# Embedding loads by pairs of chunks, a biased exponential per head, a projection per unit and a split per tile in a four-layer network

### Which function is being tuned?

```python
z = einsum('bnd,hd->bnh', patches, W) + b + pos_emb      # 768 -> 256, then the class token ahead
...
# second layer, feed-forward: 8 experts, the best 2 by a router
scores = relu(einsum('bsd,de->bse', x, Wr) + br)
router_weight = softmax(where(mask > 0, scores, -inf)) * mask
h = relu(einsum('bsd,edh->ebsh', x, W1) + b1)
y = einsum('ebsh,ehd->ebsd', h, W2) + b2
out = einsum('bse,ebsd->bsd', router_weight, y)
...
# third layer, attention: 16 heads of 64, low-rank q, k, v, rotary, residual inside
attn = softmax(einsum('bhqd,bhkd->bhqk', q, k) * scale)
out = einsum('bhqk,bhkd->bhqd', attn, v)
out = out.transpose(0, 2, 1, 3).reshape(b, s, H * DH) @ w_out.T + residual
...
# third layer, feed-forward: 4 live experts of hidden size 1408, the best 2
h = silu(einsum('td,edh->teh', xf, w1)) * einsum('td,edh->teh', xf, w3)
y = einsum('teh,ehd->ted', h, w2)
```

### What was edited?

- Embedding: patches and weights are loaded by chunk, two chunks to a semaphore, ahead of the position table and the constants. TensorE goes through the first four chunks chunk by chunk over all tiles, and through the last two tile by tile with the position matmul, which alone waits for constants and positions.
- Expert inputs: `split_x` makes high and low parts per tile as each transposed tile arrives. GpSimd holds its second weight chunk until this is done. The first experts' router bias is added by VectorE from a broadcast tile, no longer by a matmul; the wait for the router's scores is moved from ahead of the first up-projection to ahead of the first down-projection.
- Second attention: VectorE multiplies the maximum by -0.125 and ScalarE takes it as the bias of four exponentials, one per head, that also return the row sums. GpSimd's subtraction and VectorE's sum over the exponentials go. TensorE projects two of the eight chunks after each unit, waits for rotated keys by piece, and issues 6 unread matmuls in each of the first four units.
- Some semaphores are merged or renamed (`moe_z`, `a2_pj`) to stand for two earlier ones.

```diff
...
                 for e in range(E):
                     load(rows[e], None, "ld_rw" if e else "ld_rw0", bc(row[e:e + 1, :], [128, TOK]))
 
+            for c in range(PK):
+                load(patch[:, c, :], None, f"ld_t{c // 2}", dram["patches"][:, c, :])
+                load(w_tok[:, c, :], None, f"ld_t{c // 2}", dram["w_tok"][:, c, :])
+            load(pos[0:2 * SEQ, :], "pos", "ld_tok")
             load(cst[:, :], "consts", "ld_const")
-            load(pos[0:2 * SEQ, :], "pos", "ld_tok")
-            load(patch, "patches", "ld_tok")
-            load(w_tok, "w_tok", "ld_tok")
             load(w_qkv0, "w_qkv0", "ld_qkv0")
             load(ids[0:1, :], "ids", "ld_ids")
             load(w_adp[:, :], "w_adp", "ld_adp")
...
             load(w_out[:, :, :], "w_out", "ld_m")
             load(m_small[:, :, :], "m_small", "ld_m")
             load(w_r1[:, :, :], "w_r1", "ld_f1")
-            load(w_br[0:1, :], "w_br", "ld_f1")
+            load(w_br[:, :], None, "ld_f1", bc(dram["w_br"], [128, E1]))
             load(w_b1[:, :, :], "w_b1", "ld_f1")
             load(w_b2[0:E1, :], "w_b2", "ld_f1")
             load(w_gate[:, :, :], "w_gate", "ld_f1")
...
                 pe.wait_ge(sem("norm_xT"), nth_T(L, TILES - 1))
 
 
-            pe.wait_ge(sem("ld_tok"), 48)
-            pe.wait_ge(sem("ld_const"), 16)
+            def embed(i, c):
+
+                mm(PS[:N[i], i, 0:D], patch[:, c, T0[i]:T0[i] + N[i]], w_tok[:, c, :], c == 0, False)
+
+            for c in range(PK - 2):
+                if c % 2 == 0:
+                    pe.wait_ge(sem(f"ld_t{c // 2}"), 64)
+                for i in range(TILES):
+                    embed(i, c)
+            pe.wait_ge(sem(f"ld_t{PK // 2 - 1}"), 64)
             for i in range(TILES):
-                o = PS[:N[i], i, 0:D]
-                for c in range(PK):
-                    mm(o, patch[:, c, T0[i]:T0[i] + N[i]], w_tok[:, c, :], c == 0, False)
-                mm(o, const("spread")[0:2 * SEQ, 0:N[i]], pos[0:2 * SEQ, :], False, True).then_inc(sem("t_ps"), 1)
+                for c in range(PK - 2, PK):
+                    embed(i, c)
+                if i == 0:
+                    pe.wait_ge(sem("ld_tok"), 16)
+                    pe.wait_ge(sem("ld_const"), 16)
+                mm(PS[:N[i], i, 0:D], const("spread")[0:2 * SEQ, 0:N[i]], pos[0:2 * SEQ, :], False, True)\
+                    .then_inc(sem("t_ps"), 1)
 
 
             if stop >= 1:
...
                 pe.wait_ge(sem("ld_f1"), 96)
                 for i in range(TILES):
                     for c in range(KD):
-                        mm(PS[:N[i], 7, 8 * i:8 * i + 8], xT[:, c, T0[i]:T0[i] + N[i]], w_r1[:, c, :], c == 0, False)
-                    last = mm(PS[:N[i], 7, 8 * i:8 * i + 8], const("one")[0:1, :N[i]], w_br[0:1, :], False, True)
+                        last = mm(PS[:N[i], 7, 8 * i:8 * i + 8], xT[:, c, T0[i]:T0[i] + N[i]], w_r1[:, c, :],
+                                  c == 0, c == KD - 1)
                 last.then_inc(sem("moe_sc"), 1)
 
                 def up1(C):
...
                         last = weight_row(E1, range(4), (0, 0, 1, 1))
                     if C == 7:
                         last = weight_row(E1, [4], [2])
-                    last.then_inc(sem("f1_z"), 1)
+                    last.then_inc(sem("moe_z"), 1)
 
                 def down1(C):
 
                     pe.wait_ge(sem("f1_h"), C + 1)
+                    if C == 0:
+                        pe.wait_ge(sem("moe_rs"), 1)
                     down(C, F1C, 0, [v[:, C % RING1, KD * 128:W1C] for v in (hi1, lo1)],
                          [h1[:, 2 * (C % SLOTS1) + a, :] for a in (HI, LO)])
 
                 pe.wait_ge(sem("moe_x"), 1)
-                pe.wait_ge(sem("moe_rs"), 1)
                 for C in range(C1 + LAG1):
                     if C < C1:
                         up1(C)
...
                     for s in range(2):
                         for c in range(KD):
                             last = mm(PS[:, 2 + 2 * j + s, 0:HALF], w[:, c, :], half(gT[:, c, :], s), c == 0, c == KD - 1)
-                    last.then_inc(sem("a2_c"), 1)
+                    last.then_inc(sem("a2_pj"), 1)
 
                 pe.wait_ge(sem("a2_c_sb"), 2)
 
...
                         pe.wait_ge(sem("a2_r"), n - 2)
                     for eo in range(2):
                         last = mm(PS[:, 2 * (n % 3) + eo, 0:HALF], (w_uq, w_uk)[j][:, 2 * pp + eo, :], half(cT[:, j, :], s))
-                    last.then_inc(sem("a2_eo"), 1)
+                    last.then_inc(sem("a2_pj"), 1)
                     if 4 <= n < 4 + 2 * TILES:
                         values2(n - 4)
                 pe.wait_ge(sem("a2_v_sb"), 2 * TILES)
                 pe.wait_ge(sem("a2_r"), 16)
-                pe.wait_ge(sem("a2_qk_sb"), 16)
                 units = 4 * TILES
 
                 def scores2(u):
                     i, g = u // 4, u % 4
                     r = slice(T0[i], T0[i] + N[i])
+                    if u < 4:
+                        pe.wait_ge(sem("a2_qk_sb"), 10 + 2 * g)
                     if u >= 1:
                         pe.wait_ge(sem("u_sm"), u)
                     for eo in range(2):
...
                                   pt2[:N[i], u % 2, ROWS * hh:ROWS * hh + N[i]])
                     last.then_inc(sem("a2_o"), 1)
 
-                def project2(i):
-                    pe.wait_ge(sem("a2_ot"), 4 * (i + 1))
-                    if i >= 1:
+                def project2(u):
+                    i, g = u // 4, u % 4
+                    pe.wait_ge(sem("a2_ot"), u + 1)
+                    if g == 0 and i >= 1:
                         pe.wait_ge(sem("a2_h"), i)
-                    for c in range(8):
+                    for c in (2 * g, 2 * g + 1):
                         last = mm(PS[:N[i], 7, 0:D], oT2[:, 8 * (i % 2) + c, 0:N[i]], w_o2[:, c, :], c == 0, c == 7)
-                    last.then_inc(sem("a2_out"), 1)
+                    if g == 3:
+                        last.then_inc(sem("a2_out"), 1)
 
                 for u in range(units + 5):
                     if u < units:
...
                         mix2(u - 4)
                     if 3 <= u <= units + 2:
                         probs2(u - 3)
-                    if u >= 8 and u % 4 == 0:
-                        project2(u // 4 - 2)
+                    if u >= 5:
+                        project2(u - 5)
+                    if u < 4:
+                        keep_busy(7, 6)
 
 
             if stop >= 6:
...
                     if 8 <= u <= 10:
                         tiles = range(2 * (u - 8), min(2 * (u - 7), TILES))
                         last = weight_row(E2, tiles, [2 * (u % 2)] * 2)
-                    last.then_inc(sem("f2_z"), 1)
+                    last.then_inc(sem("moe_z"), 1)
 
                 def down2(C):
 
                     pe.wait_ge(sem("f2_h"), 2 * (C + 1))
+                    if C == 0:
+                        pe.wait_ge(sem("moe_rs"), 2)
                     down(C, F2C, E1, [v[:, C % RING2, 2 * KD * 128:W2C] for v in (hi2, lo2)],
                          [h2[:, 2 * (C % SLOTS2) + a, :] for a in (HI, LO)])
 
                 pe.wait_ge(sem("moe_x"), 2)
-                pe.wait_ge(sem("moe_rs"), 2)
                 for C in range(C2 + LAG2):
                     if C < C2:
                         up2(C, 0)
...
                 pool.wait_ge(sem("norm_xn"), nth("n1f", TILES - 1))
                 for q in range(C1):
                     pool.wait_ge(sem("w_hi"), q + 1)
+                    if q == 1:
+                        pool.wait_ge(sem("moe_x"), 1)
                     nc.gpsimd.tensor_tensor(lo1[:, q % RING1, :], raw1[:, q % RING1, :], as_f32(hi1[:, q % RING1, :]),
                                             ALU.subtract).then_inc(sem("w_lo"), 1)
                 rstd_of("n2")
...
                     nc.gpsimd.tensor_tensor(dst[:, 2 * pp + 1, :], rt2[:, t + 2, :], rt2[:, t + 3, :], ALU.add)\
                         .then_inc(sem("a2_qk_sb"), 1)
 
-                for u in range(UNITS2 + 1):
-                    if u < UNITS2:
-                        n = N[u // 4]
-                        s = four(sm2[:n, u % 3, :], n)
-                        pool.wait_ge(sem("u_mx"), u + 1)
-                        nc.gpsimd.tensor_tensor(s, s, bc(o2b[u % 3][:n, :].unsqueeze(2), [n, 4, n]), ALU.subtract)\
-                            .then_inc(sem("u_e"), 1)
-                    if u >= 1:
-                        k = u - 1
-                        n = N[k // 4]
-                        s = four(p2[:n, k % 4, :], n)
-                        pool.wait_ge(sem("a2_rc"), k + 1)
-                        nc.gpsimd.tensor_tensor(s, s, bc(o2b[3 + k % 2][:n, :].unsqueeze(2), [n, 4, n]), ALU.mult)\
-                            .then_inc(sem("a2_pn"), 1)
+                for u in range(UNITS2):
+                    n = N[u // 4]
+                    s = four(p2[:n, u % 4, :], n)
+                    pool.wait_ge(sem("a2_rc"), u + 1)
```

(54 more changed lines are left out.)

### What did one profiled run look like?

One profiled execution on the slowest core, in us unless ns is written; L12 is line 12 of the kernel. 1 busy time (PEld: TensorE's weight loads), 2 busy tenths in 40 slices (PEclk: granted clock), 3 DMA queues, 4 the chain that ended last, 5 costly groups with the idle time before them and its releaser, 6 DMA issues.

```text
span 874.1 us, 15633 instructions
## 1 busy us (share of the span) xinstructions
PE 776.4 (89%) x6353; PEld 685.4 (78%) x6353; DVE 483.8 (55%) x940; ACT 354.1 (41%) x704; POOL 342.4 (39%) x300
## 2 busy tenths in 40 slices
PE   4889886977999999999998799879999999999457
PEld 3676655755889999999986477678999999998345
DVE  0264559977464233333356767366565756544875
ACT  0122238724146666655522144354444444423120
POOL 0430010997064444444213666263345543402430
PEclk9899997997979999999998859989999999999659
DMA  9500040000003362212041000011422232000000
GB/s 374 195 0 2 1 193 0 1 0 1 1 1 116 132 230 97 78 69 97 2 171 46 1 2 2 1 55 41 157 73 73 74 131 87 2 1 1 3 4 25
DMA packets 11702, 55.47 MB, mean 63 GB/s; under 512 B 2450, under 2 KB 3428, under 8 KB 7536
## 3 DMA queue, kind: packets, MB, share of 16 engines
q1 hardware_dynamic: 11632, 54.49, 17.0%
HBM read 53.90 MB, written 0.58 MB: 62 GB/s over the span
## 4 chain that ended last, share of the span: by engine, by line
PE 68%; DVE 14%; POOL 8%; ACT 4%; issue 3%; DMA 2%; SPq 1%; DVEq 0%; POOLq 0%; ACTq 0%
PE PS L453 65%; POOL bc L1046 4%; POOL bc L1045 3%; PE PS L802 1%; DMA bc<-w_tok_dram 1%; DMA ring<-ws_dram 1%; PE PS L647 1%; DVE bc L1639 1%; DVE st L1430 1%; PE PS L470 1%; DVE bc L1697 1%; DVE xn L1451 1%; DVE bc L1770 1%; POOL rstd L1000 1%; DVE h L1517 1%
## 5 line engine op out<-in xcount | busy, mean ns | idle before, releaser
L453 PE MATMUL PS<-bc_r 128*128 128x272 f32 x1568 | 308.4, 290 | 4.5 <-DVE bc_r L1509 3.0
L453 PEld LDWEIGHTS PS<-bc_r 128*128 128x128 f32 x1568 | 251.9, 189 | 5.7 <-DVE bc_r L1509 3.0
L453 PE MATMUL PS<-bc_r,ring_r 128*128 128x272 f32 x784 | 225.4, 290 | 0.0
L453 PE MATMUL PS<-bc 32*32 32x68 f32 (+12 forms) x2006 | 154.5, 324 | 45.9 <-DVE bc L1948 14.6
L453 PEld LDWEIGHTS PS<-bc 32*32 32x32 f32 (+9 forms) x2006 | 110.1, 161 | 83.4 <-issue 17.4
L453 PEld LDWEIGHTS PS<-bc_r,ring_r 128*128 128x128 f32 x784 | 148.7, 190 | 0.0
L1056 POOL TENSOR_TENSOR ring_r<-ring,bc_r 128x512 fp32r<-128x512 f32 x64 | 87.2, 1365 | 98.6 <-ACT bc_r L1271 97.6
L1090 POOL TENSOR_TENSOR ring_r<-ring,bc_r 128x768 fp32r<-128x768 f32 x44 | 83.5, 1900 | 102.6 <-ACT bc_r L1353 101.6
L1737 DVE TENSOR_TENSOR bc_r<-w_in,bc_r 128x544 fp32r<-128x544 f32 x64 | 47.3, 742 | 120.4 <-ACT bc_r L1293 120.2
L453 PE MATMUL PS<-ring_r,bc_r 128*128 128x272 f32 x512 | 100.9, 292 | 1.1 <-issue 0.6
L1000 POOL TENSOR_TENSOR rstd<-var,cst 119x3 f32<-119x3 f32 (+3 forms) x16 | 14.1, 898 | 203.8 <-DVE var L1437 176.1
(11 more groups left out here) (257 smaller groups left out, 1009.0 us busy)
## 6 DMA issues: line engine op xcount, KB each, us to landing
ring<-ws_dram SPq DMA_DIRECT2D x11, 1536.0 KB, 6.6
ring<-ws_dram SPq DMA_DIRECT2D x16, 1024.0 KB, 4.9
bc<-w_cat_dram SPq DMA_DIRECT2D x1, 3080.0 KB, 16.5
bc<-weight_row SPq DMA_DIRECT2D x8, 272.0 KB, 5.5
bc<-w_o_dram SPq DMA_DIRECT2D x2, 1024.0 KB, 14.3
ring<-w_all_dram SPq DMA_DIRECT2D x8, 256.0 KB, 5.3
bc<-patches_dram SPq DMA_DIRECT2D x1, 1632.0 KB
w_in<-w_in_dram SPq DMA_DIRECT2D x1, 1024.0 KB, 5.8
```

The lines of the kernel that those rows point to most:

```text
L453: return nc.tensor.matmul(dst, lhsT, rhs, start=start, stop=stop)
```

### How long did it take before?

| | us |
|---|---|
| time, median of 3 (872.41 to 878.77) | 878.39 |
| profiled execution: own time | 876.2 |
| profiled execution: span | 874.1 |
| TensorE matmuls, busy | 776.4 (89%) |
| VectorE, busy | 483.8 (55%) |
| ScalarE, busy | 354.1 (41%) |
| GpSimd, busy | 342.4 (39%) |
| chain that ended last: TensorE / VectorE / GpSimd / ScalarE / DMA | 68% / 14% / 8% / 4% / 2% |
| mean granted TensorE clock | 0.927 |

### What was expected?

It took the kernel to be bound by TensorE or short chains feeding it. Embedding 6 us, expert inputs 2 and 2.5, second attention 15 were summed as 25 us, 2.5 kept back: 856 us, range 846 to 867.

### Did it help?

Change in run time: -2.6%.

The changed kernel takes 854.38 us (median of 4, 854.15 to 854.93) against 877.52 us before: a ratio of 0.974, interval 0.9711 to 0.9768, about 23 us. The profiled executions took 852.6 us of span against 874.1.

A forecast was written before the change was run, and what follows sets the result against it.

The forecast's parts named there:

- four places on the chain: Embedding, first experts' inputs, second experts' inputs and second attention, all on the chain that ended last: 25 us saved.
- the embedding: At the kernel's start: TensorE starts near 5.5 us instead of 11.8, same work behind it, 6 us saved.
- the attention: Second attention: steady units, clock, waiting by piece and a shorter last projection together save 15 us.
- reserve of 2.5 us: Off the whole sum: 2.5 us kept back for ScalarE's cadence and for clock given back elsewhere.
- the tail: End of second attention: the last projection shrinks from 5.4 us to one unit's quarter, 3 us saved.
- The clock: Second attention's start: unread matmuls and spread projection hold the clock up, units of 2.65 instead of 3.2, about 8 us.
- The waits by piece: Second attention's start: scores begin before GpSimd's last pieces, 2.5 us saved.
- The steady unit: Second attention at full clock: 2.75 us a unit before, ScalarE near 2.6, TensorE 2.5 after; 1.5 us saved in all.
- The expert inputs: Expert starts: about 2 us in the first without bias matmuls and score wait, 2.5 in the second splitting by tile.

### Why was the prediction right: 856 us forecast, 854.4 measured?

It had said that four places on the chain would give 25 us (its terms add up to 25.5), of which 2.5 would be lost. The time fell well inside its range. The places were right; some of the terms, and one of the causes, were not, and part of the agreement is luck: the embedding gave 1.4 us less than forecast, the attention 1 us more, and stages that the change leaves alone lost 5.3 us and gained 1.6 in the profiled executions, against which it had set only its reserve of 2.5 us.

**The main cause.** The output projection of the second attention, spread over the units instead of 8 matmuls per tile, is the largest single source of the gain that was measured, about a third of the 23 us. Put back per tile in the changed kernel, it cost 7.4 us (861.78 against 854.38), with the clock at 1.00 up to the last projection. Alone on the kernel before, it gained 7.8 us (869.66 against 877.44; ratio 0.9907, interval 0.9873 to 0.994) and shortened the stretch from the first scores to the last projection from 70.2 to 59.3 us. Taken away together with the unread matmuls it cost 10.8 us (865.13); the other 12 us belong to the rest of the change. The spread does three things. It fills TensorE's waits: on the kernel before, too, a steady unit takes 2.65 us instead of 2.8. It shortens the tail: from the last unit's transposes to the end of the last projection it was 7.1 us (560.65 to 567.70) and is 3.5 (544.24 to 547.74), where 3 us were forecast; 1.7 us of that are the clock's, which was 0.50 from 562.4 to 565.9 us in the last projection of the kernel before. And on the kernel before it brings the clock back earlier, 16 us after the first scores instead of 27.

**The clock.** The prediction gave 8 us to the stretch at 0.50, to be held up by "the unread matmuls and the spread projection", and the clock did stay up: 1.00 from the first scores on. From the first scores to the end of those behind the first tile's projection it was 29.8 us (497.51 to 527.35) and is 22.1 (490.88 to about 513.0), 7.7 saved of the 8 forecast. The step that missed is the share of each. With only the unread matmuls taken away the clock was 0.50 for 13.6 us (492.8 to 506.4), the stage grew by 2.3 us and the kernel took 854.02 us. With both taken away it was 0.50 for 23.8 us (492.5 to 516.3) and the kernel took 865.13 us. So the unread matmuls alone keep this whole stretch at 1.00, and the spread projection alone ends the low clock 10 us earlier. With the projection per tile, the stretch up to the scores behind the first projection took 29.0 us without the unread matmuls (490.2 to 519.2) and 23.5 with them (491.4 to 514.9): by this pair the clock is worth 5.5 us there, and the other 1.4 from 23.5 to 22.1 are the spread projection's at full clock. The Trainium skill, page "TensorE: Matmul & The Clock Gate", section "What's actually happening", says that "the default state is throttled, and activity releases the throttle". The trace of the kernel before agrees in the fall, just as the scores began at 497.5 us, with no matmul from 494 to 497 us; it does not bear out the rise, since TensorE was busy for all of the 17.5 us from 504 to 521.5 at a granted 0.50.

**The waits by piece.** Forecast 2.5 us. Before, the first scores came 2.8 us after VectorE's last rotation (494.69 to 497.51), behind GpSimd; after, 0.1 us (490.78 to 490.88). Right, as read from the traces; it was not undone alone.

**The steady unit.** Forecast 2.65 us, with ScalarE "near 2.6" and TensorE at 2.5. The figure was right; the cause is TensorE alone, whose own work is 2.65 us a unit (0.60 of transposes and 2.04 of the rest), since with the old exponential, a ScalarE call of 0.6 us in place of four, the unit was 2.65 us too and the kernel took 854.83 us. The four exponentials are free only as long as the projection is spread: with the projection per tile ScalarE led the chain at 2.3 us a unit, and a tile took 11.5 us where the kernel before took 11.2. The Trainium skill, page "VectorE: DVE Perf Modes", section "The TRN2 errata — SBUF-src ops pay a fixed extra latency per instruction", says that a ScalarE instruction reading SBUF pays a fixed extra cost whatever its size, so that small pieces pay it each time. The trace is in line with it: four exponentials of 119 columns take 1.5 us, one of 476 took 0.6; but the four also return row sums, and no run separates the two.

**The embedding.** Forecast 6 us, from a start at 5.5 us. It started at 7.1 us and saved 4.6 us there. The missed step is the landing: the fourth load is issued at 2.14 us and lands 4.9 us later, with eight more loads going into the same queue meanwhile, most of them 0.47 us apart; whether these delay it was not tested. The work behind it took 19.3 us (forecast 19.2). With the loads and the order of before put back the kernel took 857.15 us, 2.8 more, which is within the 3.8 us between its own executions.

**The expert inputs.** Forecast 2 us for the first experts and 2.5 for the second. From the router matmuls to the first up-projection it was 6.5 us (244.16 to 250.68) and is 3.0 (243.20 to 246.20), and of these 3.5 us 2.9 were kept up to the third layer; TensorE then waited 1.6 us once for ScalarE, behind VectorE's selection of experts. In the second experts the wait of 2.95 us is gone, but the 20 router matmuls took 3.2 us at a lower clock (mean 0.61) instead of 2.1, so that 1.9 us were gained at the start and 1.4 kept. These are readings of the two traces; the split was not run alone.

**What was given back.** The prediction kept 2.5 us for this. From the router matmuls of the first layer to its last block of matmuls the profiled execution took 44.7 us instead of 39.4, in code that the change leaves alone; all of the 5.3 us are longer TensorE work at a lower clock (0.58 at 72 to 80 us, 0.80 at 80 to 89, 0.58 at 100 to 104, where the kernel before had 1.00). This was suspected to come from the earlier start, and that fell: with the embedding as before the clock was 0.52 at 80 to 89 us, and with nothing but the spread projection on the kernel before it was 0.50 at 80 to 90 us, where the code up to there is that of the kernel before, whose own profiled execution had 1.00. The profiled executions of five kernels whose code up to there is that of the changed kernel took 41.2 to 44.7 us for it, so this stage varies between executions of the same code. What starts the fall stays open.

### What carries over to other kernels?

A block of matmuls that runs once per several units of a pipeline can be worth spreading over the units, even when TensorE looks busy (7.4 to 7.8 us here): it fills waits, evens out the load on the engine that would otherwise set the pace between the blocks, and leaves a quarter of it for the tail. Several parts of one change can protect the same stretch; take them away one at a time and together before giving one of them the credit. A saving of a few microseconds should be read where it arises, because TensorE's clock in an untouched stage can differ by as much between two executions (up to 5.3 us here).

### What did the runs show of the hardware?

TensorE stayed at 1.2 GHz while busy without a break: 17.5 of 17.5 us at a granted 0.50, with scores of 32 rows, mixes and transposes of 119 columns. In the four kernels in which the clock was low there, it rose only after the first projection matmuls had begun. In the kernel before they began at 521.3 us:

```profile
523.30:524.30 1.00, 1.00 (x3) 0.70 (x3) 0.00 (x0) 0.00 (x0) 0.00 (x0) 0.50 0.00 0
524.30:525.30 1.00, 1.00 (x5) 0.82 (x4) 0.00 (x0) 0.00 (x0) 0.00 (x0) 0.72 0.00 0
525.30:526.30 1.00, 1.00 (x6) 0.85 (x5) 0.00 (x0) 0.00 (x0) 0.00 (x0) 1.00 0.00 0
```

With the spread projection alone they began at 515.2 us and the clock rose at about 516.7; without the unread matmuls, 503.8 and 506.4; with neither, 513.5 and 516.3. Moving the projection alone moved the rise with it: from 27 us after the first scores to 16 on the kernel before, and from 26 to 16 in the changed kernel without unread matmuls. Why is not shown; in the last projection of the kernel before the clock fell, and was 0.50 for 3.5 us (562.4 to 565.9), in matmuls of the same shape but for 68 rows in place of 119.
